# Token attention with keys in zero-padded tiles of 128 rows and value products of 64 columns

**Profiler page.** How to read it: one execution, slowest core, us unless ns; L and a number is a source line. 1 busy time by engine, 2 the same in 40 slices (tenths; PEclk the granted TensorE clock), 3 DMA queues, 4 the chain that set the end, 5 groups by cost and what they waited for, 6 DMA issues and landing times.

```text
span 839.5 us, 13656 instructions
## 1 busy us (share of the span) xinstructions
PE 752.7 (90%) x4438; PEld 554.2 (66%) x4438; DVE 525.1 (63%) x1174; ACT 431.8 (51%) x887; POOL 109.2 (13%) x151
## 2 busy tenths in 40 slices
PE   3899899998898778987985997599999999999997
PEld 1687787777777636745763564266777777777786
DVE  3665666576476455535546464555677877777786
ACT  2455365454545550162132245234677777777775
POOL 4002102102101201121118001700100000000000
PEclk9899799798889897996997698589999999999999
DMA  3100100200340000000000000000000000000000
GB/s 95 47 2 17 59 0 3 71 0 3 94 104 2 1 0 2 2 0 0 0 8 1 0 1 1 0 0 0 1 0 1 14 0 13 0 0 12 0 14 8
DMA packets 19662, 12.10 MB, mean 14 GB/s; under 512 B 3106, under 2 KB 17688, under 8 KB 19627
## 3 DMA queue, kind: packets, MB, share of 16 engines
q1 hardware_dynamic: 19499, 11.50, 4.8%
q0 software_dynamic: 128, 0.16, 0.1%
HBM read 10.29 MB, written 1.21 MB: 14 GB/s over the span
## 4 chain that ended last, share of the span: by engine, by line
PE 59%; issue 25%; DVE 5%; POOL 3%; ACT 3%; POOLq 2%; DVEq 1%; SPq 1%; ACTq 0%; DMA 0%
PE ps L1011 13%; PE ps L996 12%; PE ps L904 5%; PE ps L571 5%; PE ps L933 4%; PE ps L809 3%; PE ps L826 2%; POOL ssr L554 2%; PE ps L804 2%; PE ps L620 2%; PE ps L792 2%; PE ps L1003 2%; PE ps L845 1%; PE ps L840 1%; PE ps L582 1%
## 5 line engine op out<-in xcount | busy, mean ns | idle before, releaser
L1709 ACT ACTIVATE hid<-ps,vcol_f 128x512 f32<-128x512 f32 (+1 forms) x160 | 108.0, 675 | 52.4 <-PE ps L996 49.7
L1457 DVE TENSOR_TENSOR hid_l<-hid,hid_h 128x512 fp32r<-128x512 f32 (+1 forms) x160 | 103.5, 648 | 43.1 <-ACT hid_h L1710 42.5
L1710 ACT ACTIVATE hid_h<-ps,vcol_f 128x512 fp32r<-128x512 f32 (+1 forms) x160 | 108.7, 679 | 0.0
L620 PE MATMUL ps<-v_tok,probT 128*128 128x128 f32 x512 | 75.4, 296 | 5.0 <-DVE intra L1090 4.4
L1513 ACT ACTIVATE prob<-ps,nmax 128x512 f32<-128x512 f32 x64 | 44.0, 687 | 63.9 <-DVE nmax L1078 61.6
L620 PEld LDWEIGHTS ps<-v_tok,probT 128*128 128x128 f32 x512 | 69.7, 211 | 8.3 <-issue 8.1
L1011 PE MATMUL ps<-hid_h,w_h 128*128 128x512 f32 (+1 forms) x160 | 64.3, 402 | 0.0
L996 PE MATMUL ps<-y_h,w_h 128*128 (+2 forms) x160 | 61.6, 385 | 0.1
L996 PE MATMUL ps<-y_l,w_h 128*128 (+2 forms) x160 | 60.9, 380 | 0.0
L996 PE MATMUL ps<-y_h,w_l 128*128 (+2 forms) x160 | 60.6, 379 | 0.0
L1011 PE MATMUL ps<-hid_l,w_h 128*128 128x512 f32 (+1 forms) x160 | 60.0, 375 | 0.0
(11 more groups left out here) (266 smaller groups left out, 1512.0 us busy)
## 6 DMA issues: line engine op xcount, KB each, us to landing
w<-in_L_txt_W SPq DMA_DIRECT2D x8, 256.0 KB, 2.8
w_raw<-in_L_ffn_W SPq DMA_DIRECT2D x8, 256.0 KB, 3.7
w_e<-in_L_ffn_W SPq DMA_DIRECT2D x8, 256.0 KB
x_in<-in_x SPq DMA_DIRECT2D x4, 256.0 KB, 3.7
out<-seq SPq DMA_DIRECT2D x4, 256.0 KB
w_k<-in_L_txt_Wk SPq DMA_DIRECT2D x4, 64.0 KB, 1.8
w_q<-in_L_txt_Wq SPq DMA_DIRECT2D x4, 64.0 KB, 1.9
w_v<-in_L_txt_Wv SPq DMA_DIRECT2D x4, 64.0 KB, 1.8
```

The lines of the kernel that those rows point to most:

```text
L620: mm = pe.matmul(ps[:, BANK_O, 0:2 * CH], probT[:, n % 2, j * P:(j + 1) * P], v_tok[:, j, a // 2 * 2 * CH:(a // 2 + 1) * 2 * CH], start=(j ...
L1457: dve.tensor_tensor(hid_l[:, e % 2, f, 0:width], hid[:, n % 4, 0:width], hid_h[:, e % 2, f, 0:width].bitcast(F32), ALU.subtract).then_inc( ...
L1709: act.activation(hid[:, n % 4, 0:width], ps[:, n % 4, 0:width], ACT.Gelu_apprx_tanh, bias=bias)
L1710: act.activation(hid_h[:, e % 2, f, 0:width], ps[:, n % 4, 0:width], ACT.Gelu_apprx_tanh, bias=bias).then_inc(S["up_done"], 1)
```

**Timings so far.**

| what | value |
|---|---|
| time, median of 3 (lowest to highest) | 838.57 us (837.46 to 843.2) |
| the profiled execution: its time, its span | 841.28 us, 839.5 us |
| TensorE, matmuls busy | 752.7 us (90%) |
| VectorE, ScalarE, GpSimd busy | 525.1, 431.8, 109.2 us |

**Reference program.**

```python
def _attn(q, k, v, scale):
    scores = jnp.einsum('bld,bmd->blm', q, k) / scale
    w = jax.nn.softmax(scores, axis=-1)
    return jnp.einsum('blm,bmd->bld', w, v)
...
qkv_ecg_intra = _attn(proj(ecg, w1), proj(ecg, w2), proj(ecg, w3), scale)
qkv_ecg_inter = _attn(proj(ecg, w4), proj(pcg, w5), proj(pcg, w6), scale)
ecg_out = qkv_ecg_inter + alpha * qkv_ecg_intra
qkv_pcg_intra = _attn(proj(pcg, w7), proj(pcg, w8), proj(pcg, w9), scale)
qkv_pcg_inter = _attn(proj(pcg, w10), proj(ecg, w11), proj(ecg, w12), scale)
pcg_out = qkv_pcg_inter + gamma * qkv_pcg_intra
```

**Patch.** A new tile k_strips holds four planes of 128 rows and 512 columns. GpSimd clears it once. Ahead of each turn it copies rows 32a to 32a+31 of kT into the same rows of plane a, for the four heads in order, by a product with a tile of ones. The score product of head a now takes all 128 rows of qT and plane a, and waits for that plane in the first four units. The value products stream 64 columns of v_tok, those of the head, in place of the 128 columns of a pair of heads. GpSimd's loop has its last turn written out, since there is nothing to copy there.

```diff
@@ -154,6 +154,7 @@
         xT = sb1("xT", [P, TOK])
         qT = sb1("qT", [P, TOK], F32R)
         kT = sb1("kT", [P, TOK], F32R)
+        k_strips = sb1("k_strips", [P, 4, TOK], F32R)
         v_tok = sb1("v_tok", [P, TT, 4 * CH])
         prob = sb1("prob", [P, 2, TOK])
         probT = sb1("probT", [P, 2, TOK])
@@ -275,7 +276,7 @@
 
         S = {}
         for n in ("""const_pool x_loaded qk_weights qk_repeated qk_high params txt_ids txt_embed params_later setup_psum setup_done
-                  proj_full xT_ready q_ready k_ready va_ready vb_ready
+                  proj_full xT_ready q_ready k_ready k_strip va_ready vb_ready
                   score_full max_ready prob_ready probT_full probT_ready out_full out_done
                   wq_loaded wk_loaded wv_loaded wo_loaded w1_loaded w2_loaded
                   tx_stat tx_rstd tx_resid tx_norm tx_normT tx_hT tx_k tx_q tx_v tx_kbd tx_qs tx_vs
@@ -474,6 +475,20 @@
                                base=HD, pattern=[[HD, HEADS]], channel_multiplier=-1)
             pool.drain().then_inc(S["const_pool"], 1)
 
+            pool.memset(k_strips[:, :, :].bitcast(F32), 0.0)
+            pool.drain()
+
+            def strip_keys(b):
+
+                pool.drain()
+                pool.wait_ge(S["k_ready"], nth(b, 1, 1))
+                for a in range(4):
+                    rows_ = slice(32 * a, 32 * a + 32)
+                    pool.tensor_tensor(k_strips[rows_, a, :], kT[rows_, :].bitcast(F32), ones[rows_, 0:TOK], ALU.mult).then_inc(S["k_strip"], 1)
+                pool.drain()
+
+            strip_keys(0)
+
             def rstd_txt(turn, k):
 
                 pool.wait_ge(S["tx_stat"], nth(turn, 2, k))
@@ -494,7 +509,7 @@
             pool.wait_ge(S["setup_done"], 1)
             pool.wait_ge(S["params_later"], 16 * 5)
             rstd_txt(0, 1)
-            with pool.Fori(0, LAYERS) as l:
+            def layer(l, last=False):
                 add_bias(pool, bo_r, l)
                 rstd_txt(l, 2)
                 add_bias(pool, b2_r, l)
@@ -502,11 +517,17 @@
                 pool.wait_ge(S["e_high"], nth(l, 1, 1))
                 experts = bass.ds(2 * l, 2)
                 pool.tensor_tensor(w1_l[:, experts, :], w1_raw[:, :, :], w1_h[:, experts, :].bitcast(F32), ALU.subtract).then_inc(S["e_split"], 1)
+                if not last:
+                    strip_keys(l + 1)
 
                 pool.wait_ge(S["stat_tok"], nth(l, 1, 1))
                 tiles = bass.ds(l * TILES, TT)
                 deviations(tiles, TT)
                 rstd_txt(l, 3)
+
+            with pool.Fori(0, LAYERS - 1) as l:
+                layer(l)
+            layer(LAYERS - 1, last=True)
 
             pool.wait_ge(S["stat_tok"], BATCH + 1)
             deviations(slice(TT, TILES_ALL, TILES), BATCH)
@@ -594,11 +615,11 @@
                 i, a = divmod(n, 4)
                 if n == 0:
                     pe.wait_ge(S["q_ready"], nth(b, 1, 1))
-                    pe.wait_ge(S["k_ready"], nth(b, 1, 1))
+                if n < 4:
+                    pe.wait_ge(S["k_strip"], nth(b, 4, n + 1))
                 if n >= 2:
                     pe.wait_ge(S["prob_ready"], nth(b, UNITS, n - 1))
-                rows_ = slice(32 * a, 32 * a + 3 * DQ)
-                pe.matmul(ps[:, BANK_S + n % 2, :], qT[rows_, i * P:(i + 1) * P], kT[rows_, :], start=True, stop=True).then_inc(S["score_full"], 1)
+                pe.matmul(ps[:, BANK_S + n % 2, :], qT[:, i * P:(i + 1) * P], k_strips[:, a, :], start=True, stop=True).then_inc(S["score_full"], 1)
 
             def tok_turn(b, n):
                 pe.wait_ge(S["prob_ready"], nth(b, UNITS, n + 1))
@@ -617,8 +638,8 @@
                 pe.wait_ge(S["probT_ready"], nth(b, UNITS, n + 1))
                 pe.wait_ge(S["out_done"], nth(b, UNITS, n + 1))
                 for j in range(TT):
-                    mm = pe.matmul(ps[:, BANK_O, 0:2 * CH], probT[:, n % 2, j * P:(j + 1) * P],
-                                   v_tok[:, j, a // 2 * 2 * CH:(a // 2 + 1) * 2 * CH], start=(j == 0), stop=(j == TT - 1))
+                    mm = pe.matmul(ps[:, BANK_O, 0:CH], probT[:, n % 2, j * P:(j + 1) * P],
+                                   v_tok[:, j, a * CH:(a + 1) * CH], start=(j == 0), stop=(j == TT - 1))
                 mm.then_inc(S["out_full"], 1)
 
 
@@ -1085,7 +1106,7 @@
                 i, a = divmod(n, 4)
                 s = a // 2
                 dve.wait_ge(S["out_full"], nth(b, UNITS, n + 1))
-                o = ps[:, BANK_O, a % 2 * CH:(a % 2 + 1) * CH]
+                o = ps[:, BANK_O, 0:CH]
                 if a % 2 == 0:
                     dve.tensor_scalar(intra[:, s, :], o, rsum[:, n:n + 1], mix[:, s:s + 1], ALU.mult, ALU.mult).then_inc(S["out_done"], 1)
                 else:
```

**Estimate beforehand.** TensorE's own work was taken to set the token stage's pace where units carry text work. Terms 13 + 2 - 3 - 6 gave a gain of about 6 us: 832 us, 80% range 819 to 850.

**Effect.** The kernel now needs 1.2% more time.

| what | before | after |
|---|---|---|
| time, median | 840.20 us | 851.79 us |
| ratio, 95% interval | | 1.0124 [1.0069, 1.0179] |
| profiled execution: time, span | 841.28, 839.5 us | 847.46, 845.7 us |

The kernel became about 1.2% slower. One of the four executions after was disturbed (1060.89 us at a clock of 0.621), and 851.79 us is the median with it; the other three took 847.46, 848.51 and 855.07 us, and the ratio rests on them.

The account below looks back on a forecast made before the run.

Parts of the forecast that it names:

- The values gain 2 us: Token stage, value products: loading probT's 128 columns is the floor, so streaming fewer columns gains 0.03 us a unit, 2 us.
- The way to slower: Token stage: fewer streamed columns and longer boundary stalls may keep TensorE at 1.2 GHz longer, about 849 us; slower 0.24.
- The scores gain 13 us: Token stage, score products: padding from 24 to 128 rows removes about 0.2 us a unit, 13 us in all.
- Five bare units of a turn: Some five of sixteen units sit on the score, maximum, exponential, turn loop, shortened only 0.1 us; takes off about 3 us.
- GpSimd's queue costs 6 us: Turn boundaries: tx_rs queues behind the four copies, about 2.5 us later, costing TensorE some 2 us at each of three.
- the first boundary: First of the turn boundaries: said to have room, so the 6 us for GpSimd's queue counted only three boundaries.

**Why the prediction was wrong.**

The forecast was 832 us, a gain of 6 us; measured was a loss of some 10 us, ratio 1.0124 [1.0069, 1.0179].

**The main cause of the measured outcome is the value products of 64 columns.**
Three parts add up by the ratios, taken one after the other on 838.5 us: GpSimd's copies +9.3 us (1.0111), the padded scores -15 us (to 0.9930), the 64-column values +16 us (to 1.0124), in all +10 us. The intervals make each of them uncertain by some 3 to 5 us.

- *The values gain 2 us.* This is the step that failed. The floor was read rightly: the load of probT's 128 weight columns paces the products, and 1.06 us became 1.00 us. In the 36 of 64 units where a score product follows directly, it starts 0.81 us after the first value instruction with 64 and with 128 columns; elsewhere the next product starts 0.05 us sooner. The Trainium skill, TensorE: Matmul & The Clock Gate, in the section Step-by-step: what each phase is for, says that the timing of a weight load goes by its columns; the load kept its 128 columns, and that half of the streamed columns changed so little agrees. What was left out of the sum is that the streamed columns also kept the clock up. The term was +16 us, not -2.
- *The way to slower: the clock falls for a tenth more of the stage, 849 us.* The mechanism was named and was the right one, but held for the less likely case at 0.24. It was also put down to two things at once, fewer columns and longer stalls. The runs part them: GpSimd's stalls alone left the clock at 0.91 (0.90 before), the 64 columns alone took it to 0.83. That 849 us lies so near the measured time is luck: a tenth of 260 us at half speed costs 13 us, which on 832 us gives 845; and the net fall of the mean clock, 0.90 to 0.88, is a twenty-fifth of the stage, because the padded scores had raised it (0.95 with them and 128-column values) before the 64 columns lowered it.
- *The scores gain 13 us, 0.2 us a unit.* The measured part is 13 us by the medians of the runs with the copies alone and with copies and padded scores (846.64 to 833.46 us), 15 us by the ratios. The size was right, its make-up was not. Behind the score product padding gives back 0.11 us (0.43 to 0.32 us to the next start), not 0.2: the distance of 0.24 us was read from float32r products that follow one another. With the score product issued twice, the first, behind float32 products, took 0.32 us and the second 0.23 us, though a float32 product followed it. Ahead of the score product padding gives back 0.18 us more: from the first value instruction to it 0.99 us became 0.81 us. So TensorE's own gain is 0.29 us in the 36 units where the score follows the value products directly, less where such a unit is bare, and nothing in the 16 text units that then wait for ScalarE: at most some 10 us. Between the same two runs the clock rose from 0.91 to 0.95; that this made up the rest is argued, not shown.
- *Five bare units of a turn (without text work) keep little of it, 3 us.* They kept nothing at all: two of them took 2.23 and 3.61 us from score product to score product before, 2.24 and 3.60 us after. Text units, which were counted in full, kept little too: the unit of 5.1 us became 5.0 us, since TensorE's waits for ScalarE's copies of turned text probabilities grew from 0.5 to 3.8 us in all, and those for VectorE's shifted text scores from 1.2 to 3.5 us.
- *GpSimd's queue costs 6 us.* The mechanism was right (tx_rs, a power behind the text's normalisation, comes late), the size too small: 8 to 9 us, by the copies alone (846.64 against 838.49 us), 9.5 us by moving them to ScalarE (ratio 0.0113 lower). The turn of tx_n waited up to 3.8 us, not 2. And the first boundary had less room than thought: the first score product started 1.1 us later, at 23.8 in place of 22.7 us, because VectorE's preparations slowed down beside the copies.

**What to carry to other kernels.**

A product that is bound by its weight load gains next to nothing from streaming fewer columns, and it can lose: look at the granted clock of the stretch before cutting work from it, as here, where it already fell to 1.2 GHz in places, and time such a cut by itself. Equal busy time in two traces does not mean an equal clock. Of a change in two parts, time each part alone; here the padded scores gave 15 us and the 64-column values took 16, and their sum, with the copies, read like the price of the copies. Put a preparatory copy on the engine that idles at that moment, not on the one whose next result the others wait for: the same four copies a turn cost some 10 us more on GpSimd than on ScalarE, and with the copies on ScalarE and value products of 128 columns the kernel took 820.87 us, 1.85% under the kernel before.

**What the runs showed of the hardware.**

The clock fell without a long wait. In the 7 us ahead of a fall in the changed kernel no wait of a matmul exceeded 1.08 us, and TensorE was busy for 4.26 us. Over the same work with value products of 128 columns it was busy for 4.26 us as well, with the same waits, and the clock held. The Trainium skill, TensorE: Matmul & The Clock Gate, in the section What's actually happening, says that the gate goes by how busy TensorE's array has been recently. The busy time of the trace does not show the difference here: it is equal in the two, and only the columns streamed differ.

More rows made a float32r product of 512 columns cheaper. Over 24 rows it held TensorE 0.43 us and started 0.99 us after the first of eight value instructions; over 128 rows it held TensorE 0.32 us and started after 0.81 us. A second one right behind it took 0.23 us. With the scores padded and nothing else changed, the mean clock of the token stage rose as well, from 0.91 to 0.95.

GpSimd's copies slowed some of VectorE's operations between SBUF tiles. VectorE at the start, before:

```profile
17.60 0.47 DVE L1226 TENSOR_TENSOR tmask<-padrow,causal_t 77x308 bf16<-77x308 f32 x1
18.00 0.16 DVE L1227 TENSOR_SCALAR bq<-vcol 128x4 f32<-128x4 f32 x1
```

After, with the first four copies running from 16.79 to 22.75 us:

```profile
17.18 1.37 DVE L1247 TENSOR_TENSOR tmask<-padrow,causal_t 77x308 bf16<-77x308 f32 x1
18.48 1.22 DVE L1248 TENSOR_SCALAR bq<-vcol 128x4 f32<-128x4 f32 x1
```

The first operation, 0.47 us before, ended 0.34 us behind the first copy; the second, on four columns, took 1.22 in place of 0.16 us and ended 0.03 us behind the second copy. The other way round, the third copy started while VectorE's tx<-tx,pos ran, and took 1.67 us in place of the 1.26 us of the fourth, while that operation kept its 0.68 us. The Trainium skill, GPSIMD Engine Reference, in the section Key points, says that GpSimd shares its SBUF interfaces with VectorE, and that instructions with two SBUF inputs or in a two-port mode collide; the first of the two rows and tx<-tx,pos have two SBUF inputs, which agrees. The second row has one, and no run here shows whether it ran in a two-port mode.
